# Attention block with a channel filter: order of the theta/phi products, TensorE waits, and the second copy of theta as a transfer

## The diff under test

At the end of an image TensorE does theta and phi of the next image but one, and the transposes of g, ahead of the last folded-weight products instead of behind them; the second half's transposed scores come ahead of the g products, and the first part of the attention's input comes behind the second g product. ScalarE rounds theta's high part at the end of an image instead of at the start of the next. The second copy of theta's high part, two ScalarE copies of 32x512, becomes one DMA transfer of 32x1024 on the sync queue, and the second copy of phi's high part goes from ScalarE to VectorE (but for image 1). Several semaphore waits of TensorE are left out or done once for both halves. VectorE makes theta's second low half behind the second g pooling.

```diff
--- before.py
+++ after.py
@@ -194,6 +194,7 @@
         thetaphi_done = sem("thetaphi_done")
         theta_hi_ready = sem("theta_hi_ready")
         theta_copied = sem("theta_copied")
+        theta_transferred = sem("theta_transferred")
         theta_lo_ready = sem("theta_lo_ready")
         phi_pooled = sem("phi_pooled")
         phi_hi_ready = sem("phi_hi_ready")
@@ -389,6 +390,10 @@
                         sp.wait_ge(out_evacuated[h][f], upto(1, i, par, 1))
                 sp.dma_start(out_v[2 * i + par], y[:, par]).then_inc(y_stored[par], 16)
 
+            def copy_theta(i, par):
+                sp.wait_ge(theta_hi_ready, upto(2, i, par, 2))
+                sp.dma_start(theta_aug[K:2 * K, par, :].bitcast(F32), theta_aug[0:K, par, :].bitcast(F32)).then_inc(theta_transferred, 16)
+
             def image(i, par):
                 if is_first(i, par):
                     image0()
@@ -398,6 +403,8 @@
                         sp.wait_ge(x_lo_ready[h], from_second(1, i, par, 1))
                     sp.wait_ge(phi_ready, from_second(1, i, par, 1))
                     load(i + 1, par)
+                if has_next(i, par):
+                    copy_theta(*following(i, par))
                 store(*preceding(i, par))
                 if has_next(i, par):
                     x_edges(*following(i, par))
@@ -634,16 +641,16 @@
                     act.wait_ge(y_stored[par], 16 * i)
                 nc.scalar.copy(y[:, par, f, h * HALF:(h + 1) * HALF], out_bank(i, par, h, f)).then_inc(out_evacuated[h][f], 1)
 
+            def phi1_copy():
+                act.wait_ge(phi_hi_ready, 1)
+                nc.scalar.copy(phi_aug[2 * K:3 * K, 1, :], phi_aug[0:K, 1, :].bitcast(F32)).then_inc(phi_copied, 1)
+
             def phi_high(i, par):
-                act.wait_ge(phi_pooled, from_second(2, i, par, 2))
+                if is_second(i, par):
+                    act.wait_ge(phi_pooled, 2)
+                else:
+                    act.wait_ge(phi_copied, from_second(1, i, par, 1))
                 nc.scalar.copy(phi_aug[0:K, par, :], phi_pool_ps()).then_inc(phi_hi_ready, 1)
-
-            def phi_copy(i, par):
-
-                act.wait_ge(phi_hi_ready, from_second(1, i, par, 1))
-                nc.scalar.copy(phi_aug[2 * K:3 * K, par, :], phi_aug[0:K, par, :].bitcast(F32)).then_inc(phi_copied, 1)
-
-
 
             def x0_high(h, t):
                 cols = slice(h * HALF, (h + 1) * HALF)
@@ -702,39 +709,34 @@
             ln_sums0(1)
             gT_high(0, 0)
             probabilities_high(0, 0, 0)
+            probabilities(0, 0, 0)
             theta_high(0, 1, 1)
-            probabilities(0, 0, 0)
             probabilities_high(0, 0, 1)
             theta_copy(0, 1, 0)
             theta_copy(0, 1, 1)
             probabilities(0, 0, 1)
             o_in_high(0, 0, 0)
             phi_high(0, 1)
-            phi_copy(0, 1)
+            phi1_copy()
             x_high(1, 0, 0)
             exp_sums(0, 1, 0)
             exp_sums(0, 1, 1)
             ln_sums(0, 1)
             x_high(1, 0, 1)
+            gT_high(0, 1)
+            theta_high(1, 0, 0)
+            theta_high(1, 0, 1)
             out_of_psum(0, 0, 1, 1)
-            gT_high(0, 1)
 
             def image(i, par):
                 ni, npar = following(i, par)
                 if is_first(i, par):
                     return
-                if has_next(i, par):
-                    theta_high(ni, npar, 0)
-                    theta_high(ni, npar, 1)
                 probabilities_high(i, par, 0)
                 probabilities(i, par, 0)
+                probabilities_high(i, par, 1)
                 if has_next(i, par):
                     phi_high(ni, npar)
-                    theta_copy(ni, npar, 0)
-                    phi_copy(ni, npar)
-                probabilities_high(i, par, 1)
-                if has_next(i, par):
-                    theta_copy(ni, npar, 1)
                 probabilities(i, par, 1)
                 if not has_next(i, par):
                     for h in range(2):
@@ -753,8 +755,12 @@
                 ln_sums(ni, npar)
                 if has_next_but_one(i, par):
                     x_high(i + 1, par, 1)
+                gT_high(ni, npar)
+                if has_next_but_one(i, par):
+                    theta_high(i + 1, par, 0)
                 out_of_psum(i, par, 1, 1)
-                gT_high(ni, npar)
+                if has_next_but_one(i, par):
+                    theta_high(i + 1, par, 1)
 
             over_images(act, image)
 
@@ -786,6 +792,11 @@
                     dve.wait_ge(theta_lo_ready, upto(2, i, par, 1))
                 dve.wait_ge(thetaphi_done, from_second(2, i, par, h + 1))
                 pool2(phi_pool_ps()[:, h * MH:(h + 1) * MH], thetaphi_rows(h)[K:2 * K, :]).then_inc(phi_pooled, 1)
+
+            def phi_copy(i, par):
+
+                dve.wait_ge(phi_pooled, from_second(2, i, par, 2))
+                nc.vector.tensor_copy(phi_aug[2 * K:3 * K, par, :], phi_pool_ps()).then_inc(phi_copied, 1)
 
             def split_phi(i, par):
                 dve.wait_ge(phi_pooled, from_second(2, i, par, 2))
@@ -994,12 +1005,12 @@
             maxima(0, 1, 1)
             out_of_psum(0, 0, 0, 1)
             o_in_high(0, 0, 1)
-            out_of_psum(0, 0, 0, 0)
             o_in_low(0, 0, 1)
             shifts(0, 1)
+            out_of_psum(0, 0, 0, 0)
             shift_rows(0, 1, 0)
+            shift_rows(0, 1, 1)
             out_of_psum(0, 0, 1, 0)
-            shift_rows(0, 1, 1)
 
             def image(i, par):
                 ni, npar = following(i, par)
@@ -1018,10 +1029,11 @@
                 theta_low(ni, npar, 0)
                 pool_phi(ni, npar, 0)
                 pool_phi(ni, npar, 1)
+                phi_copy(ni, npar)
                 pool_g(ni, npar, 0)
-                theta_low(ni, npar, 1)
                 split_phi(ni, npar)
                 pool_g(ni, npar, 1)
+                theta_low(ni, npar, 1)
                 maxima(ni, npar, 0)
                 o_in_low(i, par, 0)
                 maxima(ni, npar, 1)
@@ -1062,9 +1074,9 @@
                 for t in range(CT):
                     weights = proj_diff[:, 0:2 * K] if is_mixed(i) and t == 1 else proj_raw[:, t, 0:2 * K]
                     for h in range(2):
-                        if is_mixed(i):
-                            pe.wait_ge(x_summed[h], from_third(1, i, par, 1))
-                        else:
+                        if t == 0 and is_mixed(i) and h == 0:
+                            pe.wait_ge(x_summed[1], from_third(1, i, par, 1))
+                        elif t == 0 and not is_mixed(i):
                             pe.wait_ge(x_loaded[h][par], 16)
                         last = nc.tensor.matmul(thetaphi_rows(h), weights, x_raw[:, par, t, h * HALF:(h + 1) * HALF],
                                                 start=t == 0, stop=t == CT - 1)
@@ -1092,7 +1104,8 @@
                     pe.wait_ge(ident_r_ready, 1)
                 elif not is_second(i, par):
                     pe.wait_ge(out_evacuated[0][0], upto(1, i, par, 0))
-                pe.wait_ge(g_pooled, upto(2, i, par, 2))
+                if is_first(i, par) or is_second(i, par):
+                    pe.wait_ge(g_pooled, upto(2, i, par, 2))
                 for t in range(MT):
                     tile = slice(t * P, (t + 1) * P)
                     last = nc.tensor.transpose(gT_bank(i, par)[:, tile], g_pool[:, tile], ident[:])
@@ -1100,13 +1113,19 @@
 
             def scores(i, par, h):
 
-                pe.wait_ge(theta_lo_ready, upto(2, i, par, h + 1))
-                pe.wait_ge(theta_copied, upto(2, i, par, h + 1))
-                pe.wait_ge(phi_ready, from_second(1, i, par, 1))
-                pe.wait_ge(phi_copied, from_second(1, i, par, 1))
-                if is_mixed(i) and h == 0:
+                if is_second(i, par):
+                    pe.wait_ge(theta_lo_ready, upto(2, i, par, h + 1))
+                    pe.wait_ge(theta_copied, upto(2, i, par, h + 1))
+                    pe.wait_ge(phi_ready, 1)
+                    pe.wait_ge(phi_copied, 1)
+                    pe.wait_ge(prob_ready, h + 1)
+                elif h == 0:
+                    pe.wait_ge(theta_transferred, 16 * from_third(1, i, par, 1))
+
                     pe.wait_ge(g_pooled, upto(2, i, par, 2))
-                pe.wait_ge(prob_ready, upto(2, i, par, h - 1))
+                else:
+                    pe.wait_ge(theta_lo_ready, upto(2, i, par, 2))
+                    pe.wait_ge(prob_ready, upto(2, i, par, 0))
                 tiles = scores_ps[h][:, :, :].rearrange("p a (b m) -> p (a b) m", m=M)
                 for t in range(NT):
                     n0 = h * HALF + t * P
@@ -1139,10 +1158,10 @@
                 elif has_next(i, par):
                     if (h, f) == (0, 1):
                         pe.wait_ge(g_pooled, upto(2, *following(i, par), 1))
-                    elif (h, f) == (1, 0):
```

(49 more changed lines are left out.)

## The program it belongs to

```python
theta = einsum('bchw,kc->bkhw', x, theta_w).reshape(B, C // 8, HW).transpose(0, 2, 1)
phi = pool2(einsum('bchw,kc->bkhw', x, phi_w)).reshape(B, C // 8, HW // 4)
beta = softmax(einsum('bnk,bkm->bnm', theta, phi), axis=-1)
g = pool2(einsum('bchw,kc->bkhw', x, g_w)).reshape(B, C // 2, HW // 4)
o_in = einsum('bcm,bnm->bcn', g, beta).reshape(B, C // 2, H, W)
a = gamma * einsum('bchw,kc->bkhw', o_in, o_w) + x
# tpl: circular Toeplitz matrix over the 256 channels, 27 taps
out = a + einsum('fc,bchw->bfhw', tpl, a)
```

## The kernel as it stood

| | before |
|---|---|
| median of 3 runs | 280.8 us (280.72 to 280.86) |
| profiled execution: its time | 281.36 us |
| profiled execution: span | 279.6 us |
| PE busy | 268.3 us (96%) |
| ACT busy | 234.8 us (84%) |
| DVE busy | 219.4 us (78%) |
| POOL busy | 189.3 us (68%) |
| DMA queue q1, share of 16 engines | 45.9% |
| chain that ended last | PE 56%, ACT 30%, issue 7%, DMA 3% |

### Profiler output for the unedited kernel

The page is one execution under the profiler, slowest core; times in us unless marked ns, Lnnn a source line. Parts: engine busy times, 40 slices in busy tenths (PEclk is TensorE's granted clock), DMA queues, the critical chain, the costliest instruction groups (busy, mean ns, idle before and its releaser), DMA issues.

```text
span 279.6 us, 4395 instructions
## 1 busy us (share of the span) xinstructions
PE 268.3 (96%) x1168; PEld 187.8 (67%) x1168; DVE 219.4 (78%) x396; ACT 234.8 (84%) x531; POOL 189.3 (68%) x119
## 2 busy tenths in 40 slices
PE   7999999999999999999999999999999999999995
PEld 3456677676776767677676667767677676767863
DVE  4877977878778686887968788787877878787873
ACT  4789779797996979799797988979799797979862
POOL 1588987969486785958678497767949677683300
PEclk9999999999999999999999999999999999999999
DMA  7874455262654606355361645526164461406034
GB/s 205 240 207 79 151 179 167 90 155 105 194 154 166 181 32 177 136 186 159 142 146 61 199 142 179 167 112 169 64 196 150 173 173 74 122 0 194 2 154 150
DMA packets 17380, 40.10 MB, mean 143 GB/s; under 512 B 2654, under 2 KB 3578, under 8 KB 17214
## 3 DMA queue, kind: packets, MB, share of 16 engines
q1 hardware_dynamic: 16682, 39.53, 45.9%
q10 hardware_dynamic: 688, 0.46, 0.5%
HBM read 17.45 MB, written 16.78 MB: 122 GB/s over the span
## 4 chain that ended last, share of the span: by engine, by line
PE 56%; ACT 30%; issue 7%; DMA 3%; DVE 1%; POOL 1%; SPq 1%; ACTq 0%; DVEq 0%; POOLq 0%
PE psY L1069 10%; ACT prob_hi L620 9%; ACT prob L615 8%; PE psV L1204 8%; PE psY L1184 6%; ACT theta_aug L591 4%; PE psV L1208 4%; PE psZ L1113 4%; PE psY L1190 3%; ACT theta_aug L597 3%; DMA x_raw<-x 3%; PE psY L1204 2%; PE psV L1047 2%; PE psV L1045 2%; PE psV L1046 2%
## 5 line engine op out<-in xcount | busy, mean ns | idle before, releaser
L486 POOL TENSOR_TENSOR prob_lo<-prob,prob_hi 128x1024 fp32r<-128x1024 f32 x30 | 72.0, 2398 | 53.9 <-ACT prob L615 53.9
L479 POOL TENSOR_TENSOR x_lo<-x_raw,x_hi 128x1024 fp32r<-128x1024 f32 x30 | 71.6, 2387 | 9.8 <-ACT x_hi L586 8.0
L528 POOL TENSOR_TENSOR x_raw<-x_raw 128x512 f32<-128x512 f32 x28 | 36.2, 1292 | 0.0
L586 ACT CAST x_hi<-x_raw 128x1024 fp32r<-128x1024 f32 x30 | 31.1, 1037 | 1.0 <-DMA x_raw<-x 0.6
L813 DVE TENSOR_TENSOR o_in_lo<-psY,o_in_hi 128x512 fp32r<-128x512 f32 x30 | 20.7, 690 | 11.0 <-ACT o_in_hi L628 10.6
L839 DVE TENSOR_REDUCE neg_max<-psX 128x4 f32<-128x1024 f32 x15 | 18.4, 1225 | 13.0 <-PE psX L1113 13.0
L604 ACT ACTIVATE psX<-psX,neg_max 128x256 f32<-128x256 f32 x60 | 27.3, 460 | 1.4 <-DVE neg_max L839 1.4
L604 ACT ACTIVATE psZ<-psZ,neg_max 128x256 f32<-128x256 f32 x60 | 27.9, 494 | 0.0
L624 ACT CAST gT_hi<-psV 128x256 fp32r<-128x256 f32 x15 | 5.6, 373 | 24.4 <-PE psV L1098 24.4
L1184 PE MATMUL psY<-prob_hi,gT_hi 128*128 128x512 f32 x60 | 24.3, 405 | 0.5 <-ACT prob_hi L620 0.4
L1184 PE MATMUL psY<-prob_hi,gT_lo 128*128 128x512 f32 x60 | 23.7, 395 | 0.0
(11 more groups left out here) (231 smaller groups left out, 730.8 us busy)
## 6 DMA issues: line engine op xcount, KB each, us to landing
x_raw<-x SPq DMA_DIRECT2D x30, 512.0 KB, 4.6
out<-y SPq DMA_DIRECT2D x15, 1024.0 KB, 4.1
x_edge<-x_hi SPq DMA_DIRECT2D x56, 52.0 KB
x_edge<-x_lo SPq DMA_DIRECT2D x28, 52.0 KB
x_raw<-x SPq DMA_DIRECT2D x4, 256.0 KB, 4.2
x_edge<-x_hi SPq DMA_DIRECT2D x8, 104.0 KB
out<-y SPq DMA_DIRECT2D x3, 256.0 KB, 2.0
x_edge<-x_lo SPq DMA_DIRECT2D x4, 104.0 KB
```

The costliest lines, as they stand in the source:

```text
L479: nc.gpsimd.tensor_tensor(x_lo[:, par, :, cols], x_raw[:, par, :, cols], x_hi[:, par, :, cols].bitcast(F32), ALU.subtract).then_inc(x_lo_r ...
L486: nc.gpsimd.tensor_tensor(prob_lo[:, h], prob[:, h], prob_hi[:, h].bitcast(F32), ALU.subtract).then_inc(prob_lo_ready, 1)
L528: nc.gpsimd.tensor_tensor(x_raw[:, par, 0, cols], x_raw[:, par, 0, cols], x_raw[:, par, 1, cols], ALU.add).then_inc(x_summed[h], 1)
L586: nc.scalar.copy(x_hi[:, par, :, cols], x_raw[:, par, :, cols]).then_inc(x_hi_ready[h], 1)
```

## Forecast, written ahead of the run

The prediction took TensorE to bound the loop, with one real hole an image. From 280.8 us it took 5.9 for the closed holes and 0.9 for fewer waits, giving 274.0 us, range 271.0 to 277.5.

## Timing with the edit

New time over old: 0.9605, so faster.

The kernel after takes 269.8 us (median of 4 runs, 269.52 to 270.88) against 280.83 us before (280.72 to 282.08): 0.9605 of the time, 95% interval 0.9567 to 0.9642, so 11.0 us faster. The forecast was 274.0 us, at least 271.0 and at most 277.5.

The account below looks back on a forecast made before the run.

Parts of the forecast that it names:

- TensorE as the limit, with a hole that ScalarE ends: Loop: TensorE limits, with one 0.57 us hole an image until ScalarE makes the second half's probabilities; moving 1.64 us closes it.
- theta's rounding also leaves the place ahead of the probabilities: ScalarE, ahead of the second half's probabilities: theta's rounding moves away too, besides the copies; no size given.
- The size of the gain: Whole kernel: 5.9 us from closed holes (0.33 plus 0.16 us, 12 images) and 0.9 us from fewer waits.
- Fewer waits worth 0.9 us: TensorE's queue: fewer waits give some 0.05 us an image, about 1 us in all, 0.9 in the sum.
- Theta and phi in their new place, just in time: TensorE, behind the last filter product: theta and phi need a bank that VectorE frees 0.2 us ahead.
- The transfer in time: Theta's transfer has, by a count of the work in between, some 5 us until the scores want it.
- The way to a slower kernel: VectorE frees the bank 0.7 us later after phi's copy, theta's transfer queues: new 0.7 us hole, about 283 us; slower: 0.06.

## Afterwards

### Why the prediction was wrong: the direction held, the gain was sized at 6.8 us instead of 11.0

**The main cause.** TensorE sets the time, and in the loop it had holes at three hand-overs: 0.57 us an image ahead of and inside the second half's scores (ScalarE's probabilities still held their bank), 0.13 us an image at the first half's scores (VectorE's second g pooling had just ended), and in the mean 0.07 us an image at the attention's input (the high probabilities had just ended; this one about every second image). The new order of TensorE's products puts more work between each producer and its consumer. With the order of the changed kernel and all three copies back on ScalarE the kernel took 269.8 us, as the changed one did; with the old order and only the copies moved it took 274.0 us. So the order is enough for the whole 11.0 us, and the copies' place is worth nothing once the order is there.

For the large hole the traces show which part of the order it is. With the copies back, ScalarE had the probabilities made 8.25 us after the start of g's transposes, 8.06 us in the kernel before; TensorE reached the scores that overwrite them after 7.72 us of products before and after 8.86 us in the new order, in which the transposes come ahead of the last folded-weight products. For the hole at the first half's scores one swap shows it: with the attention's input ahead of the second g product again the kernel took 271.8 us and the 0.13 us an image was back. The hole at the attention's input was not tried by itself. The run with the copies back also kept VectorE's new order and the left-out waits; putting the waits back by themselves changed nothing (269.9 us).

**TensorE as the limit, with a hole that ScalarE ends: right.** Moving the copies alone closed that hole. The prediction took this as what the change does, and it is one of two ways to do it. The other is the order: the changed kernel leaves ScalarE's probabilities 1.9 us of room, and with the 1.64 us of copies back 0.6 us of it was left, as a wait of 0.4 us on ScalarE went away with them. That theta's rounding also leaves the place ahead of the probabilities was wrong: in the changed kernel ScalarE still makes it between g's transposes and the probabilities, in 0.57 and 0.58 us.

**The size of the gain: wrong, and this is the step that failed.** The prediction priced one hole, with 0.33 us of counted waiting plus 0.16 us that overlap hides, times 12 images, 5.9 us, and put every other hand-over at nothing. From start to start that hole measures 0.718 - 0.229 = 0.49 us and its wake in the next step 0.08 us, and over the whole execution the two come to 7.2 us. The other two hand-overs, 0.13 and 0.07 us an image, come to 3.0 us. The first of them could be seen in the trace before: the view of the scores' line has VectorE's g pooling with 3.5 us in 12 waits, on the weight load. The three together are 10.2 of the 11.5 us between the spans of the two profiled executions; the rest is spread over many small steps. That the kernel with only the copies moved took 274.0 us, the forecast's own number, does not bear the sum out: its 6.7 us are the closed large hole less a wider one at the first half's scores, without any wait left out.

The Trainium skill says in "Trainium Kernel Development and Optimization", section Performance Expectations, that matmul busy time is a bad metric because matmuls are pipelined. The trace agrees: PE is busy for 96% of the span before and for 98% after, which would leave room for little, while the step from image to image fell by 5%.

**Fewer waits worth 0.9 us: wrong for this kernel.** With all of them put back the changed kernel took 269.9 us against 269.8. In the old kernel, leaving them out was worth 0.9 us (280.74 to 279.8, ratio 0.9969, interval 0.9952 to 0.9985), all of it at late hand-overs that the order removes anyhow. The prediction gave 0.05 us an image without a row behind it; that this is what the old kernel shows (0.047 us) is luck, and with the holes closed it does not add.

The Trainium skill says in "Perfetto Trace Analysis", section Identifying Dependency Chains, that instructions which wait on several engines may have separate semaphore instructions inserted ahead of them. The trace agrees: TensorE's queue has 11.5 of them an image before and 3.6 after. In the new order their number explains no time: with some 10.5 an image an image still took 15.69 us.

**Theta and phi in their new place, just in time: right.** The prediction saw the bank freed 0.2 us ahead. The low half of the attention's input ends on VectorE at 157.76, the products start at 158.07, and the step from the last filter product is 0.33 us where the step into the same products was 0.32 us before, so it costs 0.01 us an image. The waits of the weight load (in total, times, longest) show VectorE there:

```profile
PEld psY L1081 <- DVE o_in_lo L824: 4.5, 12, 0.4
```

**The transfer in time: right.** The prediction gave it some 5 us from its issue until the scores want it. It is issued at 146.67 and the scores read it at 152.17, 5.5 us later; it lands after 2.3 us, so 3.2 us are to spare. The Trainium skill gives in "DMA: Bandwidth & Descriptors", section Anatomy of one DMA, for a DMA that GpSimd issues, a fixed part of some 2.0 us. This one was issued from the sync queue, and its 2.3 us for 128 KB are of the same size.

**The way to a slower kernel did not come, but part of its mechanism is real.** It had VectorE late because of phi's copy. With only the copies moved that happened at another place: the pooling came late and the first half's scores started 0.36 to 0.42 us after the last filter product instead of 0.25. That cost about 0.13 us an image of what closing the large hole gave. In the changed kernel it is gone (0.23 us): theta's second low half is behind the pooling and the g product is earlier. With the g product late again and the low half still behind, the step was 0.26 us.

### What to carry to other kernels

When an engine works without pause but for a few hand-overs, measure each from start to start of its instructions, against the usual step, weight loads included, and count every one of them; a busy share or one list of waits shows only the largest. Then see whether another order of the limiting engine's own work puts enough between producer and consumer, before moving work to other engines: here the order gave all, while moving work alone opened the next hole wider. Leaving out waits that are already met gained nothing in the new order and 0.9 of 280.7 us in the old, where some hand-overs came late.

### What the runs showed that was not expected

A late hand-over costs more than its wait: after the hole at the second half's scores, the step between the first two 256-column products was 0.193 us where 0.116 is usual, and at the first half's scores, where the start was only 0.02 us late, the next step was 0.223 us against 0.119. In the changed kernel with the attention's input put back ahead of the second g product it was the same, 0.223 us. So a hand-over that is just in time cost 0.10 us that no row lists as waiting of the matmul. Why the next step is longer, no run tells.

Taking 1.64 us an image off ScalarE, the engine that ended the large hole, was worth 6.7 us in the old order and nothing in the new one.
